# Unread identity matmuls placed in TensorE's waits at the end of a four-part kernel

**Trace summary.** How to read it: one execution, slowest core, us unless ns; L and a number is a source line. 1 busy time by engine, 2 the same in 40 slices (tenths; PEclk the granted TensorE clock), 3 DMA queues, 4 the chain that set the end, 5 groups by cost and what they waited for, 6 DMA issues and landing times. The chain is left out here.

```text
span 379.3 us, 6725 instructions; the slowest of 8 cores (376.5 to 379.3 us)
## 1 busy us (share of the span) xinstructions
PE 350.4 (92%) x2556; PEld 204.6 (54%) x2556; DVE 261.1 (69%) x451; ACT 247.7 (65%) x462; POOL 91.4 (24%) x146
## 2 busy tenths in 40 slices
PE   7788789999999999999999998899999999996991
PEld 2344243333333333333335275889999999995651
DVE  0788979999999999999900426564436445589574
ACT  1199338888888888888897844644543463762562
POOL 2731100001010403503010402553432153133244
PEclk9899959999999999999999999999999999998555
DMA  6100067010000000010000000000000000000000
GB/s 164 71 0 0 4 227 234 6 31 3 14 19 3 29 4 31 2 31 4 23 10 29 3 2 1 3 0 2 0 2 1 2 0 2 2 0 2 1 1 28
DMA packets 10568, 9.38 MB, mean 25 GB/s; under 512 B 4936, under 2 KB 7656, under 8 KB 10408
## 3 DMA queue, kind: packets, MB, share of 16 engines
q1 hardware_dynamic: 9064, 8.86, 7.7%
q10 hardware_dynamic: 1472, 0.09, 0.3%
HBM read 8.45 MB, written 0.32 MB: 23 GB/s over the span
## 5 line engine op out<-in xcount | busy, mean ns | idle before, releaser
L468 DVE TENSOR_REDUCE b_half_max<-ps 128x2 f32<-128x1024 f32 x128 | 151.1, 1218 | 13.0 <-PE ps L537 12.5
L412 ACT ACTIVATE b_early<-ps 128x512 f32<-128x512 f32 (+1 forms) x236 | 136.3, 634 | 28.5 <-PE ps L663 16.3
L663 PE MATMUL ps<-b_q,b_k 64*128 64x512 f32 x256 | 89.9, 455 | 0.3 <-DMA b_q<-b_shift_t 0.3
L537 PE MATMUL ps<-b_k,b_q 64*128 64x512 f32 x256 | 84.3, 467 | 4.1 <-DVE b_half_max L468 2.9
L589 PE MATMUL ps<-b_early,b_v 128*9 128x256 f32 (+1 forms) x888 | 76.9, 418 | 2.2 <-ACT b_outs L374 1.3
L663 PEld LDWEIGHTS ps<-b_q,b_k 64*128 64x128 f32 x256 | 37.7, 189 | 55.6 <-ACT b_early L412 44.1
L537 PEld LDWEIGHTS ps<-b_k,b_q 64*128 64x128 f32 x256 | 34.7, 190 | 13.2 <-DVE b_half_max L468 8.1
L302 POOL TENSOR_TENSOR held_attended<-b_outs,a_xt 128x512 f32<-128x512 f32 x7 | 8.9, 1274 | 128.3 <-DMA a_xt<-inverse_rows 128.3
L589 PEld LDWEIGHTS ps<-b_early,b_v 128*9 128x9 f32 x888 | 13.2, 88 | 42.6 <-issue 21.5
L1340 DVE SCALAR_TENSOR_TENSOR d_state<-d_state,held_keep,ps 128x512 f32<-128x512 f32 x14 | 10.5, 748 | 30.5 <-PE ps L1607 29.5
L1032 ACT ACTIVATE d_qkv<-ps 128x256 f32<-128x256 f32 x32 | 11.9, 382 | 25.9 <-DVE d_by_sin L1220 25.9
(11 more groups left out here) (230 smaller groups left out, 510.4 us busy)
## 6 DMA issues: line engine op xcount, KB each, us to landing
a_xt<-inverse_rows SPq DMA_DIRECT2D x7, 256.0 KB
held_wqkv<-in_wqkv SPq DMA_DIRECT2D x1, 1536.0 KB, 8.4
a_xt<-in_xT SPq DMA_DIRECT2D x2, 256.0 KB, 4.7
b_early<-in_cos SPq DMA_DIRECT2D x2, 256.0 KB, 7.0
b_early<-in_sin SPq DMA_DIRECT2D x2, 256.0 KB, 7.4
b_q<-b_shift_t SPq DMA_DIRECT2D x32, 4.0 KB
held_residual<-in_x SPq DMA_DIRECT2D x1, 512.0 KB, 7.7
held_w<-in_w SPq DMA_DIRECT2D x2, 256.0 KB, 6.4
```

The source lines that it names most:

```text
L412: nc.scalar.activation(target, source, ACT.Exp, scale=float(1.0 / np.sqrt(np.float32(HD)))).then_inc(probs_ready, at_once)
L468: nc.vector.tensor_reduce(half_max[:, u % 2, qb, keys, at - 1:at + 1], max_ps[:, bank - 1:bank + 1], AX.X, ALU.max).then_inc(max_read, 1)
L537: nc.tensor.matmul(max_ps[:, m % MAX_BANKS], q[rows_of(hh), pair_of(j, hh), first:first + P], k_[rows_of(hh), pair_of(j, hh), keys * N:(ke ...
L663: nc.tensor.matmul(scores_of(n), k_[rows_of(h), pair_of(j, h), kb * P:(kb + 1) * P], q[rows_of(h), pair_of(j, h), half * N:(half + 1) * N] ...
```

**Old kernel.**

- time, median of 3 runs: 382.17 us (381.92 to 382.99)
- time of the profiled execution: 381.28 us
- its span, slowest core: 379.3 us (cores 376.5 to 379.3)
- mean granted TensorE clock of that core: 0.940
- busy: PE, DVE, ACT, POOL: 350.4, 261.1, 247.7, 91.4 us

**Reference program.**

```python
    # retention, summed over heads, then a norm over groups
    out = (jnp.swapaxes((Q @ K.T) * D, -2, -1) @ V).sum(axis=1)
    x = out.reshape(B * T, GROUPS, C // GROUPS)
    xn = (x - x.mean(-1)) * jax.lax.rsqrt(x.var(-1) + EPS)
    ...
    x = _layernorm(x + out)
    # coupling network
    gf = _global_net(x.mean(axis=1, keepdims=True), ...)
    out = x
    for _ in range(3):
        h = _gelu(out @ w1 + b1)
        h = _gelu(h @ w2 + b2)
        h = _gelu(h @ w3 + b3)
        tf = _sigmoid(h @ w4 + b4)
        combined = 0.7 * gf + 0.3 * tf
        coupling = 0.1 + adaptive_range * (combined - 0.5) * 2.0
        out = out + coupling * _twist(out)
    x = _layernorm(x + out)
```

**Patch.** Before the first wait behind the retention's last matmul and at twelve more places, TensorE gets 2, 3 or 14 f32 matmuls of the 128x128 identity with itself. They write 128 columns of the first bank of PSUM, nothing reads them, and they signal nothing. There are 41: 25 in the norm and the turns, 4 around the first pair's layer 3 of the second cycle, and 12 in the third cycle, from its first layer 2 on. The other instructions and their waits are unchanged.

```diff
--- before.py
+++ after.py
@@ -1663,14 +1663,24 @@
                 pe.wait_ge(layer_read[m], read_at("layer3", cycle))
                 nc.tensor.matmul(l23_ps[m][:, W:W + PAIR], g3[:, m], w4_block[:], start=True, stop=True).then_inc(layer_done[m], 1)
 
+            def keep_warm(count):
+
+                for _ in range(count):
+                    nc.tensor.matmul(wide_ps[0][:, 0, 0:P], ident[:], ident[:], start=True, stop=True)
+
+            keep_warm(3)
             pe.wait_ge(out_read, START + CPB)
             take_mean(0)
+            keep_warm(14)
             turn_own(1)
+            keep_warm(2)
             straight(1)
             take_mean(1)
             turn_own(0)
+            keep_warm(3)
             straight(0)
             twist(0)
+            keep_warm(3)
             take_mean(2)
             turn_own(2)
             pe.wait_ge(context_ready, 1)
```

**Estimate beforehand.** TensorE at half clock was taken to own about 16 of 18.7 us of the chain to the second cycle's `tanh_t`, with GpSimd and VectorE setting the end; 382.17 - 4.1, with 0.5 allowed back, gave 378.6 us, range 376.8 to 384.0.

**Effect.**

| | before | changed |
|---|---|---|
| time, median | 382.05 us | 388.77 us |
| time of the profiled execution | 381.28 us | 388.61 us |
| its span, slowest core | 379.3 us (core 6) | 386.6 us (core 3) |
| mean granted clock of that core | 0.940 | 0.940 |

A forecast was written before the change was run, and what follows sets the result against it.

The forecast's parts named there:

- the stretch ran at half clock because of the gap in the norm: Norm: clock falls at about 347.3 us behind 0.43 us of work in 2.5; fourteen added matmuls would keep it up.
- the clock would then hold most of the way through the coupling network: Behind the norm, to the second cycle's `tanh_t`: full clock mostly holds, with 0.5 us allowed back for the rest.
- the way to the other side: Clock falls anyway, at 347 or in the thin first cycle; about 3 us of matmuls on the chain, 385 us; slower 0.24.
- the third cycle's added matmuls have slack behind GpSimd: Third cycle: GpSimd and VectorE set the end, so the matmuls added there have slack; no size given.
- The price of a pair: Added matmuls between coupling layers: a pair costs 0.45 us at full clock, 0.9 us if the clock falls.
- the losing case: Clock falls all the same, a pair costs 0.9 us, about 3 us lie on the chain: 385 us; slower 0.24.
- fourteen matmuls hold the first turn back by 0.9 us: Norm, after the first mean: fourteen matmuls take 3.15 us, about 345.3 to 348.4, and delay the first turn 0.9 us.
- the first pair's layer 1 come 0.9 us earlier: Replayed order with halved matmuls: the first pair's layer 1 comes out about 0.9 us earlier, added matmuls counted.
- the second cycle's `tanh_t` would come 4.1 us earlier: Second cycle: `tanh_t`, which starts GpSimd's chain at 366.35, comes about 4.1 us earlier with added matmuls counted.

The follow-up runs named there:

- the second: The changed kernel run once more with no edit, beside the kernel before at 382.88 us: 387.36 us, ratio 1.0128.

**Why the prediction was wrong.**

The prediction was 378.6 us, a gain of 3.5; the measured time was 388.77, a loss of 6.7 and outside the range of 376.8 to 384.0. The main cause of the loss: TensorE's clock fell again before the second cycle, so that the twelve unread matmuls of the third cycle ran at half clock, six pairs of 1.15 us each in the path that sets the end, where the slack was 1.1 us. With these twelve alone added the kernel took 386.12 us against 382.00; with the change less these twelve it took 382.65 against 382.88. With the waits of the first two cycles filled too, so that the granted clock stayed at 1.00 through the third cycle, the kernel took 382.18 us with 15 matmuls more than the change has; from the start of GpSimd's second-cycle chain to the end of the span it took 13.5 us, 17.9 in the changed kernel and 13.0 before, with the same twelve matmuls in both kernels that have them.

**That the stretch ran at half clock because of the gap in the norm, and that matmuls in the gap would hold it: right.** Before, the clock fell at about 347.3 us, in a window with 0.43 us of TensorE work in 2.5; with the gap filled it stayed at 1.00 there. The 25 matmuls of the norm alone gave 379.90 us against 382.00. The Trainium skill, page "TensorE: Matmul & The Clock Gate", Part 1, has a gate of two states set by how busy the array has been; the traces agree on the two states, with 1.00 and 0.50 and mixtures of them only in windows in which it switched, but a TensorE that was busy without a gap was not always granted full clock (last section).

**That the clock would then hold most of the way through the coupling network: wrong, the first step that failed.** It fell on the slowest core at about 360.8 us, 14 us behind the retention's last matmul, behind a window with 1.71 us of TensorE work in 2.5, and on the other cores 14 to 17 us behind. Full clock had shortened the first cycle's matmuls and so opened its waits for ScalarE, 0.23 us for `f_g` and 0.56 for `f_g2s` in this stretch. Between 10 and 14 us behind the retention's last matmul TensorE was busy for 3.97 of 4.00 us before and for 3.21 in the changed kernel, slowest cores, before above and changed below; the figure behind the comma is TensorE's busy time, the third from the end the granted clock:

```profile
353.88:357.88 4.00, 3.97 (x20) 2.48 (x20) 2.06 (x12) 1.67 (x5) 0.56 (x3) 0.50 0.00 0
356.50:360.50 4.00, 3.21 (x26) 2.05 (x23) 2.72 (x14) 2.71 (x10) 1.39 (x6) 1.00 0.00 0
```

The prediction named this as the way to the other side but took it for the less likely case. That the fall is a matter of those waits is shown by the kernel in which they were filled: it stayed at 1.00 to TensorE's last matmul.

**That the third cycle's added matmuls have slack behind GpSimd: wrong, and the largest miss.** The slack was real but small. Before, these rows stood near the end:

```profile
371.37 0.58 PE L1664 MATMUL ps<-f_w_block,f_g 64*128 64x2 f32 x2 [0.45 <-ACT f_g L1145]
371.99 0.26 ACT L1155 ACTIVATE f_tanh_t<-ps,f_half_b 128x2 f32<-128x2 f32 x1 [0.67 <-PE ps L1664]
373.37 0.16 DVE L1426 TENSOR_TENSOR f_turn_step<-f_by_range,f_tanh_t 128x4 f32<-128x4 f32 x1 [1.44 <-POOL g_moments L990]
```

VectorE's last turn waited for GpSimd's `moments` until 373.37 us, and the `tanh_t` that came from TensorE's last matmul was done at 372.25: 1.1 us of slack for matmuls of 6.9 us. The last matmul moved from 27.5 to 33.7 us behind the retention's end and the end of the span from 34.9 to 40.0, 1.1 us less. Even at full clock they did not fit: there a pair took 0.64 us, six pairs 3.8, and the last matmul still came at 29.2 and the end at 35.5.

**The price of a pair, 0.45 us at full clock and 0.9 at half: too low.** Fourteen in a row behind others on the whole array took 3.23 us, 0.23 each, as forecast. Between coupling layers a pair took 0.64 us at full clock and 1.15 at half. Together with the claim of slack this made the losing case, which the prediction priced at 385 us, too cheap: by 3.8 us against the first measurement and by 2.4 against the second, 387.36.

**That fourteen matmuls hold the first turn back by 0.9 us: right, 1.0 measured, but what hangs on it was missed.** The chain of the changed kernel from these fourteen on (L1669, two records each; L1622 is the turn):

```profile
348.01 3.23 PE ps L1669 x28
351.24 0.12 PE ps L1622
351.36 0.02 issue
351.39 0.28 ACT f_xt L1128
351.67 0.22 ACT e_deviation L1059
351.88 0.02 issue
351.91 0.36 DVE e_inverse L1285
```

ScalarE takes the copy of the turn ahead of the last part's deviation, for which VectorE waits; so the last part of the norm comes late as well, and with it layer 1's input. The forecast had the first pair's layer 1 come 0.9 us earlier; its layer 2 came 0.3 us earlier behind the last matmul on the slowest cores (10.0 to 9.7 us) and 0.2 us later by the median of all eight (9.5 to 9.7). With nine for the fourteen every later step came 0.9 us earlier and the kernel took 378.66 us instead of 379.90.

**That the second cycle's `tanh_t` would come 4.1 us earlier: wrong.** In the changed kernel GpSimd's chain, which waits for it, started 22.1 us behind the retention's last matmul, 21.9 before. With the norm's 25 matmuls alone it started at 20.1, a gain of 1.8; the four around layer 3 of the second cycle, at half clock, took 2.0 of it back. Full clock all the way did not bring the forecast gain either: with every wait of the first two cycles filled and the clock at 1.00 the chain started at 22.0, and TensorE worked without a gap from the first cycle to its last matmul. What full clock would give there without added matmuls stays open, as no run had it.

**What to carry to other kernels.**

Unread matmuls that hold the clock paid here only where a wait was at least as long as they were, and only up to the next gap that was left open. So fill the gap that lowers the clock and no more (9 and not 14 here, worth 1.2 us), and then look at which gap full speed opens next, since faster matmuls make the following stretches thinner. Added matmuls past the point where the clock had fallen cost nearly twice their price at full clock (1.15 against 0.64 us a pair) and gave nothing back, so price each group at both clocks, and work out each engine's slack in microseconds before calling it slack.

**What the hardware showed that was not expected.**

At half clock a pair of identity matmuls between coupling layers took 1.15 us, at full clock 0.64, and in a long run of equal matmuls at full clock 0.46. At full clock one, two and three between coupling layers took 0.42, 0.64 and 0.86 us in the chain of the kernel with the waits of the first two cycles filled: 0.2 us for entering or leaving and 0.22 for each. In the norm of the changed kernel, between matmuls that use the whole array, three took 0.67 us, 0.22 each and nothing besides (three and one in the filled kernel, then three in the norm; two records each):

```profile
363.12 0.86 PE ps L1669 x6
364.36 0.42 PE ps L1669 x2
346.50 0.67 PE ps L1669 x6
```

The neighbours in the coupling network use parts of the array (`128*64`, `64*128`, `32*128` in the rows), the added ones all of it (`128*128`). The Trainium skill, page "TensorEngine Tiling (Array Packing)", Key Properties, says that changing the tiling mode drains TensorE. The 0.2 us there and their absence in the norm agree with that, but no run here changed the shape alone, so it is argued and not shown.

A TensorE that was busy without a gap did not by that alone get its clock back: with the third cycle's twelve alone it stayed at 0.50 on the slowest core although TensorE was busy without a gap for the last 11 us of its work (368.51 to 379.53 us), while one core of the changed kernel, measured again, was granted full clock in the third cycle, at about 371.4 us. What made the difference stays open.
